# A gated convolution on one core: merged row sums, a row gate on another engine, and a new order of transfers

**Trace summary.** How to read it: one execution, slowest core, us unless ns; L and a number is a source line. 1 busy time by engine, 2 the same in 40 slices (tenths; PEclk the granted TensorE clock), 3 DMA queues, 4 the chain that set the end, 5 groups by cost and what they waited for, 6 DMA issues and landing times.

```text
span 3624.9 us, 139123 instructions
## 1 busy us (share of the span) xinstructions
PE 3379.0 (93%) x52244; PEld 1632.9 (45%) x52244; DVE 3486.9 (96%) x2253; ACT 2961.5 (82%) x6274; POOL 1856.2 (51%) x779
## 2 busy tenths in 40 slices
PE   2999999999999999999999999999999999999997
PEld 1444444444444444444444444444444444444443
DVE  8899999999999999999999999999999999999995
ACT  2788888888888888888878888888888888888886
POOL 2455554545555455555545555545555555555553
PEclk9999999999999999999999999999999999999998
DMA  5366666666666666666666666666666766666655
GB/s 141 90 157 154 149 158 153 159 151 158 153 160 152 154 159 150 160 150 157 153 154 150 162 151 152 157 151 159 151 158 151 159 151 155 153 150 158 161 133 102
DMA packets 1115266, 547.03 MB, mean 151 GB/s; under 512 B 65712, under 2 KB 1114544, under 8 KB 1114544
## 3 DMA queue, kind: packets, MB, share of 16 engines
q1 hardware_dynamic: 1114544, 537.33, 64.2%
HBM read 268.63 MB, written 268.44 MB: 148 GB/s over the span
## 4 chain that ended last, share of the span: by engine, by line
SPq 62%; issue 20%; PE 8%; DVE 4%; POOL 3%; ACT 2%; DMA 1%; POOLq 0%; ACTq 0%; DVEq 0%
SPq L237 32%; SPq L229 30%; PE conv_ps L689 5%; PE pos_ps L689 2%; POOL gated L277 2%; DVE sp_buf L545 1%; DVE fold L563 1%; ACT sp_buf L333 1%; POOL rstd L266 1%; DVE sums L574 1%; DVE sp_buf L555 1%; DMA out<-sp_buf 1%; ACT junk L397 0%; DVE mx L587 0%; DVE fold L567 0%
## 5 line engine op out<-in xcount | busy, mean ns | idle before, releaser
L689 PE MATMUL conv_ps<-gated,W_conv 64*32 64x512 f32 x49152 | 2849.2, 595 | 76.4 <-ACT sp_buf L333 42.0
L689 PEld LDWEIGHTS conv_ps<-gated,W_conv 64*32 64x32 f32 x49152 | 1168.7, 106 | 1571.1 <-issue 1501.3
L277 POOL TENSOR_TENSOR gated<-gate_w,gate_hr 128x2048 f32<-128x2048 f32 x256 | 919.5, 3614 | 994.8 <-DVE gate_hr L629 986.8
L333 ACT ACTIVATE sp_buf<-conv_ps,weights 128x512 f32<-128x512 f32 x1024 | 690.1, 675 | 411.2 <-DMA out<-sp_buf 220.6
L266 POOL TENSOR_TENSOR rstd<-var_e,consts 128x1 f32<-128x1 f32 x256 | 348.6, 1362 | 686.2 <-ACT var_e L370 686.2
L545 DVE SCALAR_TENSOR_TENSOR sp_buf<-xt,negm,sp_buf 128x2048 f32<-128x2048 f32 x256 | 600.2, 2345 | 57.8 <-ACT sp_buf L387 57.2
L555 DVE SCALAR_TENSOR_TENSOR sp_buf<-sp_buf,kfac,xt 128x2048 f32<-128x2048 f32 x256 | 602.1, 2352 | 9.0
L637 DVE SCALAR_TENSOR_TENSOR gated<-xt,negm,gated 128x2048 f32<-128x2048 f32 x256 | 596.2, 2369 | 7.4 <-POOL gated L277 7.4
L574 DVE TENSOR_REDUCE sums<-xt 128x16 f32<-128x2048 f32 x256 | 583.4, 2280 | 0.0
L587 DVE TENSOR_REDUCE mx<-xt 128x2 f32<-128x4096 f32 x128 | 564.4, 4409 | 0.0
L356 ACT ACTIVATE junk<-sp_buf,negm 128x2048 bf16<-128x2048 f32 x256 | 512.9, 2003 | 39.9 <-ACT share L349 39.0
(11 more groups left out here) (80 smaller groups left out, 1752.2 us busy)
## 6 DMA issues: line engine op xcount, KB each, us to landing
xt<-in_x SPq DMA_DIRECT2D x2048, 128.0 KB, 2.8
out<-sp_buf SPq DMA_DIRECT2D x2048, 128.0 KB, 2.5
weights<-in_by_channel SPq DMA_DIRECT2D x1, 116.5 KB, 2.1
S_chan<-in_same_channel SPq DMA_DIRECT2D x1, 64.0 KB, 1.9
masks<-in_row_masks SPq DMA_DIRECT2D x1, 12.0 KB, 2.0
```

The lines of the kernel that those rows point to most:

```text
L277: nc.gpsimd.tensor_tensor(gated[:, d, j, 1:1 + NB, 1:1 + W], gate_w[:, d, j].unsqueeze(1).to_broadcast([P, NB, W]), gate_hr[:, d, j].unsqu ...
L333: nc.scalar.activation(sp_buf[:, g, k * BB:(k + 1) * BB], conv_ps[:, k], ACT.Identity, bias=V["b_s3"], accum_out=sums2).then_inc(evac, 1)
L689: return nc.tensor.matmul(ps, lhsT, rhs, start=start, stop=stop)
```

**Old kernel.**

| what | value |
|---|---|
| median of 3 runs | 3622.36 us (3620.46 to 3626.31) |
| profiled execution, its own time | 3626.78 us |
| span of the profiled execution | 3624.9 us |
| VectorE busy | 3486.9 us, 96% |
| TensorE busy | 3379.0 us, 93% |
| ScalarE busy | 2961.5 us, 82% |
| POOL busy | 1856.2 us, 51% |
| POOL idle ahead of its gate products, in all | 994.8 us, of it 986.8 us until the scaled row gate was done |
| chain of work that ended last, by engine | SyncE's issues 62%, issue 20%, TensorE 8%, VectorE 4% |

**Task.**

```python
gx = gn(x).reshape(256, 16, 128, 128)          # normalised over the whole group
ch = conv1x1(concat([mean(gx), max(gx)]), w_cc, b_cc)
channel_weight = sigmoid(gn(ch))
hw = conv1x1(concat([row means, column means]), w_s1, b_s1)
pos_h = sigmoid(conv1x1(hw of rows, w_ph, b_ph))
pos_w = sigmoid(conv1x1(hw of columns, w_pw, b_pw))
sx = conv3x3(gx * pos_h * pos_w, w_s3) + b_s3
spatial_weight = sigmoid(gn(sx))
out = x + gx * channel_weight * spatial_weight
```

**Patch.** The row sums of both groups of a unit become one operation, after both groups have come. The scaled row gate goes from VectorE to POOL, ahead of the gate products. POOL's end factor goes between the two gate products. ScalarE makes the gates ahead of the evacuation of the last band of the unit before. Loads and stores go through the eight row residues in the order 0, 4, 1, 5, 2, 6, 3, 7, so that consecutive ones lie in different halves of the partitions. The bytes and the number of transfers stay.

```diff
+        ROW_ORDER = [r + half for r in range(RB // 2) for half in (0, RB // 2)]
...
-                        for r in range(RB):
+                        for r in ROW_ORDER:
                             sp.dma_start(xt[row_partitions(r), vs, j], come[r]).then_inc(x_in[vs][j], 16)
...
-                        for r in range(RB):
+                        for r in ROW_ORDER:
                             sp.dma_start(to[r], sp_buf[row_partitions(r), g]).then_inc(stored[g], 16)
...
+            def scaled_row_gate(u, s):
+
+                pool.wait_ge(gates_done, 4 * u + 4)
+                if later(u, 2):
+                    pool.wait_ge(gp_done, 2 * (u - 1))
+                nc.gpsimd.tensor_tensor(gate_hr[:, s % 2], gate_h[:, s % 2],
+                                        rstd[:, s, 0:2].unsqueeze(2).to_broadcast([P, 2, NB]),
+                                        ALU.mult).then_inc(ghr_done, 1)
...
                 if real(a):
+                    scaled_row_gate(a, sa)
                     gate_products(a, sa, 0)
+                if real(t):
+                    end_factor(t, q)
+                if real(a):
                     gate_products(a, sa, 1)
                 if real(b):
                     rstd2_power(b, sb_, 0)
-                if real(t):
-                    end_factor(t, q)
...
+                if real(a):
+                    gates(a, sa)
                 if real(b):
                     evacuate(b, sb_, 7)
-                if real(a):
-                    gates(a, sa)
...
-                nc.vector.tensor_reduce(sums[:, s % 2, j], xt[:, s, j], AX_X, ALU.add).then_inc(sums_done, 1)
+                nc.vector.tensor_reduce(sums[:, s % 2].rearrange("p j b -> p (j b)"),
+                                        xt[:, s].rearrange("p j b w -> p (j b) w"), AX_X,
+                                        ALU.add).then_inc(sums_done, 1)
...
                 if real(e):
-                    row_sums(e, se, 0, loads(k, q, 3))
-                if real(a):
-                    scaled_row_gate(a, sa)
-                if real(e):
-                    row_sums(e, se, 1, loads(k, q, 3))
+                    row_sums(e, se, loads(k, q, 3))
                     totals(e, se)
```

More of the change, by code:

```diff
@@ L273, in gate_products @@
                     pool.wait_ge(ghr_done, u + 1)
-                    pool.wait_ge(gates_done, 4 * u + 4)
                 if later(u, 2):
@@ L567, in fold_columns, with row_sums @@
                 nc.vector.tensor_tensor(fold4[:], fold8[:, :, 0:4], fold8[:, :, 4:8], ALU.add).then_inc(fold4_done, 1)
-            def row_sums(u, s, j, come):
-                dve.wait_ge(x_in[s][j], come)
+            def row_sums(u, s, come):
+                for j in range(2):
+                    dve.wait_ge(x_in[s][j], come)
                 if later(u, 2):
                     dve.wait_ge(pos_mm, u - 1)
-                nc.vector.tensor_reduce(sums[:, s % 2, j], xt[:, s, j], AX_X, ALU.add).then_inc(sums_done, 1)
+                nc.vector.tensor_reduce(sums[:, s % 2].rearrange("p j b -> p (j b)"),
+                                        xt[:, s].rearrange("p j b w -> p (j b) w"), AX_X,
+                                        ALU.add).then_inc(sums_done, 1)
             def totals(u, s):
-                dve.wait_ge(sums_done, 2 * u + 2)
+                dve.wait_ge(sums_done, u + 1)
                 if later(u, XS):
@@ L621, in mean1 @@
                 nc.vector.tensor_scalar(negm[:, s], norm_ps[:, 2:4], -1.0, None, ALU.mult).then_inc(negm_done, 1)
[L623 to L631, removed]
             def modulate(u, s, j):
@@ L737, in positions @@
                     if real(c):
-                        pe.wait_ge(sums_done, 2 * c + 2)
+                        pe.wait_ge(sums_done, c + 1)
                         pe.wait_ge(fold4_done, c + 1)
```

**Estimate beforehand.** VectorE (27.2 us a unit) and SyncE were both taken as full; VectorE's 0.15 + 0.09 + 0.34 = 0.58 us a unit made 74 us, half counted, 37 us, giving 3585 us, 8 in 10 between 3535 and 3630.

**Effect.** The edit hardly moved the run time (-0.31%).

The changed kernel takes 3614.87 us (median of 7 runs, 3606.45 to 3617.31) against 3622.85 us for the kernel before (7 runs on the same chip, 3620.46 to 3630.36). The ratio is 0.9969, with a 95% interval from 0.9957 to 0.9982: 8 us less, where 37 were forecast. The profiled execution took 3617.31 us, its span is 3615.5 us.

The account below looks back on a forecast made before the run.

Parts of the forecast that it names:

- VectorE's saving: On VectorE: merged sum, row gate and tiny product together save 0.15 + 0.09 + 0.34 = 0.58 us a unit, 74 us over 128.
- The tiny product behind the maximum: On VectorE: with POOL's products ending earlier, it falls from 0.52 to some 0.18 us, 0.34 us a unit.
- the merged sum: On VectorE: two row sums of 2.28 us become one, near the maximum's 4.41 us, saving about 0.15 us a unit.
- the row gate: On VectorE: the scaled row gate leaves, but mostly overlapped its neighbours, so only 0.09 us a unit is saved.
- The strongest way to the other side: POOL's products, about 2 us earlier, cost VectorE's two-operand products 0.3 us or more a unit beyond savings: about 3660 us; slower 0.16.
- half of VectorE's saving: Whole kernel: part of VectorE's 74 us may be lost in waits for stores, so half, 37 us, is likeliest: 3585 us.
- Alternating halves: On SyncE: might shorten the stretched issues, left open with no size; the number of issues stays.

**Why the prediction was wrong.**

The main cause: SyncE, which issues the transfers, sets the pace of the kernel, and the change leaves its issues, their register instructions and its loop as they were. Its bodies followed each other every 27.63 us before and after the change, without a wait for results. With SyncE's loop written out in both kernels (constant addresses, no register instructions, no turn), so that it waits for results, the change is worth 62.9 us (3590.70 to 3527.76 us); with the loop as it is, 8 us (3622.85 to 3614.87).

**VectorE's saving: right in kind, a sixth too large.** The forecast was 0.58 us a unit. Where nothing made VectorE wait, units followed each other every 27.18 us before and 26.69 us after, a saving of 0.49 us; averaged over 500 to 2800 us, VectorE's units stayed at SyncE's pace, 27.6 us apart in both kernels. The tiny product behind the maximum fell from 0.52 to 0.18 us as forecast. The forecast had booked 0.15 us for the merged sum and another 0.09 us for the row gate. From the first sum to the totals took 4.61 us before in most bodies, with the row gate in between, and 4.45 us after: 0.16 us for both. The row gate had cost almost nothing: the two sums around it started 2.29 us apart (1511.90 and 1514.19), as long as one sum takes (2.28).

**POOL's start under VectorE's products: the feared loss did not come.** The strongest way to the other side was that POOL's products, ready earlier, would slow VectorE. They did start earlier, 2.1 us ahead of the end of a VectorE product with two operands. The POOL product took 5.59 us there and 3.60 us under a reduction, and VectorE's took its usual 2.35 us. Over all 256 such products, POOL's mean rose from 3.61 to 4.54 us, and VectorE's stayed at 2.35. The Trainium skill, page SBUF — State Buffer, section on SBUF's two separate sides, says that the two share a port pair as an "exclusive lock", which counts for VectorE operations with two SBUF inputs as here: who starts first holds it for the whole instruction. The trace agrees on both sides: POOL lost 2.0 us in the case above, and before the change VectorE's tiny product lost 0.34 us to a POOL product that was already running.

**The step that failed: half of VectorE's saving was counted as gain.** The prediction had read that SyncE waited only 1.3 us in 1,500 and that neither engine had much room alone, and then still booked 37 of 74 us. An engine that hardly ever waits for results, as SyncE here, is not ahead of the others, it is behind. What VectorE finished earlier lay until SyncE came to store it; the buffers came free no sooner, ScalarE waited 180.1 us for them in 1,500 instead of 103.7, and VectorE 39.7 us for ScalarE instead of 13.7. The Trainium skill, page Perfetto Trace Analysis, section What "DMA-bound" means, lists as one of the bounds the sequencer that issues the transfers, seen as a track that "is solid DMA slices". This trace agrees: block follows block there, with 0.2 us of waiting for results in 1,500.

**Alternating halves: forecast as possibly nothing, and it was next to nothing.** The order alone, put into the kernel before, gave 0.9987 of its time; the changed kernel with the old order took 0.9958 of before, with the new one 0.9969. The prediction had left this open.

**The 8 us.** The direction was as forecast; the size was a fifth of the 37 us. Of the 9.4 us between the two profiled spans, 1.9 lie ahead of the first store (128.78 and 126.86 us), 5.3 in the next 119 bodies and the rest in the end. The 8 us are too small to be put to one part of the change, and no run did so.

How far SyncE alone explains the pace was tested twice. One needless semaphore increment ahead of each store, 0.06 us each and about 1.0 us a unit, slowed the whole kernel by 0.45 us a unit, 1.6%. With half the bytes of every store left out, a quarter of the traffic, SyncE still did not wait for results from 1000 to 2500 us, and the time fell by some 32 us (3614.87 to 3582.82); without the register instructions and the loop it had fallen by 87 (to 3527.76). About half of the added increments' time was taken up, by shorter blocks of loads among others; why some of SyncE's issues are stretched was not found.

**What to carry to other kernels.**

The busy table leaves out the engine that only issues transfers. Look at its own waits: if it never waits for results, suspect its issues to be the bound, whatever share the computing engines show; here a saving elsewhere turned into waits for buffers. Take the gain from the pace of that engine, body by body, and first make its stream shorter (constant addresses, no loop turn): the same saving was worth 8 us behind it and 63 us with it out of the way.

**What the runs showed of the hardware that had not been expected.**

- Turning SyncE's loop cost 2.62 us at one turn of the changed kernel and 2.5 to 3.2 us at all 18, and its bodies with such a turn took about 30.5 us instead of 27. The Trainium skill, page Advanced Engine Details and Errata, section Control Flow Timing, gives some 108 ns for a compare and branch; the whole turn cost twenty-four times that, and for the price of a turn the measurement decides. What fills the turn no run told.
- A store of half the bytes took as long to issue (585 ns median) as a whole one (578 ns).
- Without the register instructions the median issue became longer (616 ns against 578 for a store of the changed kernel, 608 against 563 for a load), so part of the time between issues came back in the issues. A row of 8 stores still took 5.9 or 5.6 us instead of 6.8 or 6.4, and 16 loads 11.6 instead of 13.0.
